# A graph network kernel: edge columns in blocks of 1, 2, eleven times 4, and 2 groups

**Profiler page.** One profiled execution on the slowest core, in us unless ns is written; L12 is line 12 of the kernel. 1 busy time (PEld: TensorE's weight loads), 2 busy tenths in 40 slices (PEclk: granted clock), 3 DMA queues, 4 the chain that ended last, 5 costly groups with the idle time before them and its releaser, 6 DMA issues.

```text
span 9090.9 us, 69233 instructions
## 1 busy us (share of the span) xinstructions
PE 6191.5 (68%) x20977; PEld 2676.8 (29%) x20986; DVE 4835.3 (53%) x6600; ACT 2520.0 (28%) x3945; POOL 3542.7 (39%) x3839
## 2 busy tenths in 40 slices
PE   3976985432178878867676767675675689999950
PEld 1433432221033322222222222222344544444420
DVE  4562331122254445578686768686465646666640
ACT  1652331110032211111111111111321156666630
POOL 3777745464523333153444434343603500000026
PEclk9997887755599989888787888787787889999975
DMA  2004557786753387779798989798502400000000
GB/s 78 8 13 151 205 197 74 65 65 59 50 123 68 59 193 225 217 205 275 203 260 217 254 216 260 216 259 183 40 12 21 11 14 14 14 14 14 10 19 18
DMA packets 529270, 1044.74 MB, mean 115 GB/s; under 512 B 100271, under 2 KB 273795, under 8 KB 528516
## 3 DMA queue, kind: packets, MB, share of 16 engines
q1 hardware_dynamic: 411588, 965.27, 29.5%
q0 software_dynamic: 117312, 75.04, 21.1%
HBM read 825.32 MB, written 215.21 MB: 114 GB/s over the span
## 4 chain that ended last, share of the span: by engine, by line
PE 41%; DMA 19%; POOL 12%; DVE 11%; issue 11%; ACT 5%; SPq 1%; POOLq 0%; DVEq 0%; ACTq 0%
POOL gathered L717 7%; DMA blocks<-net 5%; PE ps L847 4%; PE ps L1264 4%; DMA gathered<-table,idx_slot 4%; DMA ring<-net 3%; PE ps L909 3%; PE ps L929 3%; POOL pair_slot L717 2%; DMA x_block<-x_sp 2%; DMA x_sp<-x_block 2%; PE ps L1026 2%; PE ps L1027 2%; POOL out_dram L831 2%; PE ps L1031 1%
## 5 line engine op out<-in xcount | busy, mean ns | idle before, releaser
L717 POOL DMA_INDIRECT gathered<-table,idx_slot x2288 | 2227.7, 974 | 1728.8 <-DVE ring L2015 738.4
L2015 DVE TENSOR_TENSOR ring<-ring,ps 128x1024 f32<-128x1024 f32 x780 | 935.4, 1215 | 276.5 <-DMA ring<-net 248.1
L847 PE MATMUL ps<-mats,gathered 128*128 128x128 f32 x1092 | 218.0, 336 | 1059.2 <-DMA gathered<-table,idx_slot 901.0
L929 PE MATMUL ps<-ring,mats 128*32 128x512 f32 x3120 | 613.6, 700 | 199.4 <-DVE ring L2015 124.9
L847 PE MATMUL ps<-mats,w 128*128 128x128 f32 x1404 | 283.2, 350 | 504.0 <-DVE w L2467 257.0
L826 POOL COPY idx_slot<-idx_run_end 128x16 int32<-128x16 int32 x13 | 2.6, 198 | 1561.4 <-SPq L699 1544.9
L710 POOL COPY idx_slot<-idx_row 128x16 int32<-128x16 int32 x143 | 31.2, 218 | 1260.5 <-SPq L504 1137.1
L847 PEld LDWEIGHTS ps<-mats,gathered 128*128 128x128 f32 x1092 | 153.4, 170 | 1246.0 <-DMA gathered<-table,idx_slot 974.8
L2081 DVE SCALAR_TENSOR_TENSOR blocks<-ps,bias,ring 128x512 f32<-128x512 f32 x300 | 224.5, 748 | 381.9 <-PE ps L1031 381.7
L909 PE MATMUL ps<-ring,mats 128*32 128x512 f32 x832 | 377.9, 635 | 62.9 <-DVE scan L1922 49.1
L1264 PE MATMUL ps<-w,en 128*128 128x512 f32 x832 | 398.2, 637 | 0.0
(11 more groups left out here) (278 smaller groups left out, 12982.7 us busy)
## 6 DMA issues: line engine op xcount, KB each, us to landing
ring<-net SPq DMA_DIRECT2D x988, 512.0 KB, 6.2
blocks<-net SPq DMA_DIRECT2D x260, 512.0 KB
net<-ring SPq DMA_DIRECT2D x208, 512.0 KB, 2.9
table<-w SPq DMA_DIRECT2D x195, 256.0 KB, 2.9
gathered<-table,idx_slot POOLq DMA_INDIRECT x2496, 3.7
x_sp<-x_block SPq DMA_DIRECT2D x117, 256.0 KB, 5.8
x_block<-x_sp SPq DMA_DIRECT2D x117, 256.0 KB, 5.6
d_block<-d_sp SPq DMA_DIRECT2D x104, 256.0 KB, 6.2
```

What stands on the lines that cost most here:

```text
L717: pool.indirect_dma_start(dests(k), None, rows, bass.IndirectOffsetOnAxis(ap=dst[:, k:k + 1], axis=0)).then_inc(done, 16)
L847: last = nc.tensor.transpose(dst[:, k * P:k * P + P], src[:, k * P:k * P + P], mat["ident"])
L929: last = mm(message[t * D:t * D + D, :], adders[2 * m + c], ring[slot][:, c * W:c * W + W], start=(m == 0 and c == 0), stop=(m == PAIRS // ...
L2015: v.tensor_tensor(pair, pair, state, ALU.mult).then_inc(sig["pr"][S_], 1)
```

**Starting point.**

- median of three runs: 9074.09 us (9073.46 to 9093.71)
- profiled execution, own time: 9092.69 us
- its span, first to last instruction: 9090.9 us
- busy in the span: PE, DVE, POOL, ACT: 6191.5, 4835.3, 3542.7, 2520.0 us
- mean granted TensorE clock: 0.837 of full speed
- read from memory, written: 825.32 MB, 215.21 MB

**Task.**

```
x = x + sage(h)        # two layers; mean-free sums of neighbours, 32 -> 64 -> 32
x = x + gcn(h)         # three layers with degree norms, 32 -> 128 -> 128 -> 32
x = x + mpnn(h)        # w_e = relu(e @ en1.T) @ en2.T  (32 x 32 for each edge); six steps of
                       #   m = relu(segment_sum(out[src] @ w_e, dst) + bias);  out = gru(m, out)
x = x + relations(h)   # two layers, a weight matrix for each of 8 relations, mixed by 4 truth values
```

**Change tried.** Shorter blocks at both ends, and a new order at two places.

W becomes 128, the unit of padding, and WB = 512 is the width of tiles. The edges are now padded to 49 groups (6272 columns), and `block_sizes` cuts them in 14 blocks: 1, 2, eleven times 4, and 2 groups. All instructions on edges get the width of their block (`fit`, `col`, `blk`, `wd`, `tl`), counts of semaphores follow the sizes, and a matrix piece of a short block is 128 or 256 KB, out of a row of 4 KB in `net`. The node stage keeps its sizes under new names (LANES, WB).

P5 goes over to the column order with the ring of 8. In the GRU passes block 0's destination cell stands ahead of its source cell on TensorE, ScalarE and VectorE; ScalarE first waits until the whole table has landed, since its cells write tiles that the table is stored from. The later blocks keep their order. The core of the diff:

```diff
-W = 512
-Q = W // P
+W = P
+WB = 512
+Q = WB // P
 T = 4
...
-CHAINS = 2
+LANES = 2
+CHAINS = LANES * WB // W
...
-        before[key] = self.base[key] + per * blocks
+        starts = [sum(counts[:i]) for i in range(blocks + 1)] if counts else [per * i for i in range(blocks + 1)]
+        self.base[key], self.uses[key] = before.get(key, 0), starts
+        before[key] = self.base[key] + starts[blocks]
...
-        return i * self.uses[key][0] + (self.base[key] + sub)
+        return self.uses[key][i] + (self.base[key] + sub)
...
+def block_sizes(groups):
+
+    ramp = [1, 2] if groups > 2 * Q else []
+    rest = groups - sum(ramp)
+    return ramp + [Q] * (rest // Q) + ([rest % Q] if rest % Q else [])
+
...
+    SIZES = block_sizes(EC // P)
+    EB = len(SIZES)
+    q_of = lambda i: SIZES[i]
+    wd = lambda i: q_of(i) * P
+    tl = lambda i: q_of(i) * T
+    col_of = lambda i: sum(SIZES[:i]) * P
...
         def matrix_load(q, i, k):
 
-            if q is p_["P5"]:
-                return (i * PAIRS + k) % RING, (i * PAIRS + k) // RING
-            n = [p_[name] for name in GRU_PASSES].index(q) * EB * PAIRS + i * PAIRS + k
-            return n % WIDE, n // WIDE + len(range(n % WIDE, EB * PAIRS, RING)) * (n % WIDE < RING)
-
-        by_quarter = [(t, m) for t in range(T) for m in range(PAIRS // T)]
+            n = [p_[name] for name in MESSAGE_PASSES].index(q) * EB * PAIRS + i * PAIRS + k
+            return n % WIDE, n // WIDE
...
         def col(i):
-            return bass.ts(i, W)
+            return bass.ds(col_of(i), wd(i))
 
         def blk(t, i):
-            return t[:, bass.ts(i, W)]
-
-        def summed(u, par):
-
-            return pA[u] if u == S_ else G[par][D_]
+            return t[:, bass.ds(col_of(i), wd(i))]
+
+        def fit(t, i):
+            return t[:, 0:wd(i)]
+
+        def gathered_by(blocks, par):
+
+            passes, more = divmod(blocks, halves(EB)[par])
+            return 16 * T * (passes * sum(SIZES[par::2]) + sum(SIZES[par::2][:more]))
+
+        def summed(u, par, i):
+
+            return fit(pA[u], i) if u == S_ else fit(G[par][D_], i)
...
 
-                t, m = (by_quarter if q is p_["P5"] else by_column)[k]
+                t, m = by_column[k]
                 n, (slot, _) = i * PAIRS + t * (PAIRS // T) + m, matrix_load(q, i, k)
-                if q is p_["P5"]:
-                    sp.wait_ge(sig["rd"][S_], q.n("rd", S_, i, k) + 1 - RING + CREDIT)
-                elif q is p_["P6"] and i == 0 and k < WIDE:
-                    sp.wait_ge(sig["rd"][S_], q.n("rd", S_, 0) + CREDIT)
-                else:
-                    sp.wait_ge(sig["rd"][S_], q.n("rd", S_, i, k) + 1 - WIDE + CREDIT)
+                sp.wait_ge(sig["rd"][S_], q.n("rd", S_, i, k) + 1 - WIDE + CREDIT)
                 settle(sp)
-                sp.dma_start(ring[slot], net[n:n + 1, :, :].rearrange("a p f -> p (a f)")
+                sp.dma_start(ring[slot][:, 0:2 * wd(i)], net[n:n + 1, :, 0:2 * wd(i)].rearrange("a p f -> p (a f)")
                              ).then_inc(dma["ld_w"][slot], 16)
...
-                nc.gpsimd.tensor_copy(dst[:], index[:, bass.ds(i * TILES, TILES)]).then_inc(s_slot, 1)
+                nc.gpsimd.tensor_copy(dst[:, 0:tl(i)], index[:, bass.ds(tb(i), tl(i))]).then_inc(s_slot, 1)
                 pool.wait_ge(s_slot, i * per + (base + sub + 1))
                 settle(pool)
-                for k in range(TILES):
+                for k in range(tl(i)):
...
 
-            def conv_step(q, i):
-                return {0: lambda: conv_head(q, i), 5: lambda: conv_norm(q, i, centre), 7: lambda: conv_norm(q, i, variances),
-                        12: lambda: conv_norm(q, i, scales), 14: lambda: conv_lin(q, i), 15: lambda: copies(q, i, 0)}
-            for run in conv_step(q, 0).values():
-                run()
+            conv_head(q, 0)
+            for stage in (centre, variances, scales):
+                conv_norm(q, 0, stage)
+            conv_lin(q, 0)
+            copies4(q, 0)
             for i in range(EB):
-                edge_messages(q, i, conv_step(q, i + 1) if i + 1 < EB else {})
+                more = i + 1 < EB
+                if more:
+                    conv_head(q, i + 1)
+                edge_sums4(q, i, 0)
+                if more:
+                    conv_norm(q, i + 1, centre)
+                edge_sums4(q, i, 1)
+                if more:
+                    conv_norm(q, i + 1, variances)
+                edge_sums4(q, i, 2)
+                if more:
+                    conv_norm(q, i + 1, scales)
+                    conv_lin(q, i + 1)
+                    copies4(q, i + 1)
+                edge_sums4(q, i, 3)
             tables("T5", "P5")
 
...
+            def bank_read(q, kind, u, i):
+
+                if (u, i) == (D_, 0):
+                    return
+                if u == D_ or i == 1:
+                    pe.wait_ge(sig[kind][S_], q.n(kind, S_, i - (u == S_)) + 1 + CREDIT)
+                else:
+                    pe.wait_ge(sig[kind][D_], q.n(kind, D_, max(i - 1, 0)) + 1 + CREDIT)
 
...
 
             for k, name in enumerate(GRU_PASSES):
                 q = p_[name]
-                gru_head(q, 0)
-                for u in SPACES:
+                for u in (D_, S_):
+                    if u == S_:
+                        gru_head(q, 0)
                     gru_reset(q, u, 0)
                     gru_update(q, u, 0)
                     gru_hidden(q, u, 0)
...
+            def message_in(q, u, i):
+                act.wait_ge(sig["head"][u], q.n("head", u, i) + 1 + CREDIT)
+                f(fit(w[0][u], i), summed(u, i % 2, i), ACT.Relu, bias=one_col("conv_b")).then_inc(sig["m"][u], 1)
+
+            def cell(q, u, i):
+                act.wait_ge(sig["gr"][u], q.n("gr", u, i) + 1 + CREDIT)
+                act.wait_ge(sig["u1"][u], q.n("u1", u, i) + CREDIT)
+                f(fit(w[1][u], i), fit(pB[S_], i), ACT.Sigmoid, bias=one_col("r")).then_inc(sig["r"][u], 1)
+                act.wait_ge(sig["gz"][u], q.n("gz", u, i) + 1 + CREDIT)
+                act.wait_ge(sig["u2"][u], q.n("u2", u, i) + CREDIT)
+                f(fit(w[2][u], i), fit(both_z, i), ACT.Sigmoid, bias=one_col("z")).then_inc(sig["z"][u], 1)
+                gru_new(q, u, i)
+
             for k, name in enumerate(GRU_PASSES):
                 q = p_[name]
                 for i in range(EB):
-                    for u in SPACES:
-                        act.wait_ge(sig["head"][u], q.n("head", u, i) + 1 + CREDIT)
-                        f(w[0][u][:], summed(u, i % 2), ACT.Relu, bias=one_col("conv_b")).then_inc(sig["m"][u], 1)
-                    for u in SPACES:
-                        act.wait_ge(sig["gr"][u], q.n("gr", u, i) + 1 + CREDIT)
-                        act.wait_ge(sig["u1"][u], q.n("u1", u, i) + CREDIT)
-                        f(w[1][u][:], pB[S_], ACT.Sigmoid, bias=one_col("r")).then_inc(sig["r"][u], 1)
-                        act.wait_ge(sig["gz"][u], q.n("gz", u, i) + 1 + CREDIT)
-                        act.wait_ge(sig["u2"][u], q.n("u2", u, i) + CREDIT)
-                        f(w[2][u][:], both_z, ACT.Sigmoid, bias=one_col("z")).then_inc(sig["z"][u], 1)
-                        gru_new(q, u, i)
+                    if i:
+                        for u in SPACES:
+                            message_in(q, u, i)
+                        for u in SPACES:
+                            cell(q, u, i)
+                    else:
+                        for b in range(ROWS):
+                            stored(act, "st_tab", b, p_[f"T{5 + k}"].last("st_tab", b) + 1)
+                        for u in (D_, S_):
+                            message_in(q, u, i)
+                            cell(q, u, i)
                 tables(f"T{6 + k}")
...
-                return {1: lambda: conv_sum(q, i), 2: lambda: conv_scale(q, i), 4: lambda: conv_add(q, i),
-                        8: lambda: norm_variance(q, space, i), 9: lambda: norm_root(q, space, i),
-                        10: lambda: norm_refine(q, space, i), 13: lambda: norm_apply(q, space, i, hb)}
+                return {0: lambda: conv_sum(q, i), 1: lambda: conv_scale(q, i), 2: lambda: conv_add(q, i),
+                        8: lambda: norm_variance(q, conv_space, i), 9: lambda: norm_root(q, conv_space, i),
+                        10: lambda: norm_refine(q, conv_space, i), 13: lambda: norm_apply(q, conv_space, i, [fit(x, i) for x in conv_out])}
             for run in conv_step(q, 0).values():
                 run()
             for i in range(EB):
-                edge_messages(q, i, conv_step(q, i + 1) if i + 1 < EB else {})
+                column_messages(q, i, conv_step(q, i + 1) if i + 1 < EB else {})
             tables("T5", "P5")
 
...
-                for run in (*gru_step(q, 0).values(), *own_step(q, 0).values()):
+                steps = gru_step(q, 0)
+                for run in (steps[0], steps[15], own_step(q, 0)[3], steps[8], steps[10], steps[11]):
                     run()
```

571 lines of the change are left out of this document (269 added, 302 removed).

**Outcome.** Run time went down by 5.2%.

The changed kernel takes 8611.05 us (median of 8 runs, 8594.03 to 8621.22) where the kernel before takes 9082.62 beside it (8 runs): a ratio of 0.9479, with 95% interval 0.9469 to 0.9490. The forecast was 8624. The profiled execution went from 9092.7 us to 8613.2, 479.5 less, where the sum said 450 less. But the 479.5 do not come from where the sum put them.

What follows compares the result with a forecast made beforehand. No single owner of the chain: POOL, engine chains, TensorE (P5), or VectorE and DMA both nearly full (P6 to P10). Terms -56, -111, -155, -128 make -450; 9092.7 less 450 and 18.6 gives 8624 us, range 8535 to 8715.

Steps and rivals of the forecast that it cites:

- set-up and P0: Start of kernel: fewer indirect DMAs, P0 beginning 38 us earlier, cheaper short blocks; together -56 us.
- P4: Pass P4: 39.8 us a block, short blocks at 0.45 to 0.6 of that; -14 us.
- P13: Last pass, paced by POOL: 12 indirect DMAs of 1.28 us fewer, one more block end; -13 us.
- Rival C: Every pass with a chain: a short block costs as much as a full one; 9112 us, chance 0.03.
- the 2.1 us that a short load was to keep: Short blocks' 128 and 256 KB loads: by the skill's rule, no cheaper than full ones; 59 us more in six passes.
- the ramp in the GRU passes: P6 to P10: small first blocks 1, 2, then 4 groups, and fewer groups; 31 us a pass, -155 for five.
- Block 1 at 30 and block 2 at 56: Start of a GRU pass: us after the first gather when these blocks begin, with three groups done by 56.
- one of my signs of being wrong: Any pass: short blocks costing more than two thirds of full ones would show the forecast wrong.
- the price of three groups in the other passes: Passes outside P5 to P10: short blocks priced at 0.4 (one group) and 0.6 (two) of a full block.
- P11's own terms: P11, 380 us: 22 of gathers become 8, 13 blocks of 27.4 become 11 plus 15, 19, 19; -16.
- P5's block: P5: column order cuts a block from 46.1 to 38.5 us; the pass goes from 663 to 535, -128.
- a second sign of being wrong: P5: VectorE waiting longer than 8 us a block would show the forecast wrong.

Runs made afterwards that it cites:

- column order alone: Kernel before with only P5's edge sums put in the column order of P6 (52 groups, 13 equal blocks, source cell first): 0.9940 of before.
- a flat one with the new first cells: Changed kernel with 12 blocks of 4 groups, then 1, in place of the short first blocks; destination cell still first: 0.9467 of before.
- the flat kernel: Changed kernel with 12 blocks of 4 groups, then 1, and block 0's source cell first again: 0.9477 of before.

**Why the prediction was right or wrong.**

The total came right by luck, as errors of both signs cancel. The table has differences in us, from one first gather to the next, in the profiled executions. The last three columns take the change apart: column order alone against before (another chip, same program in the other passes), three groups fewer, and the ramp (both pairs on one chip). Each cell comes from single executions, and the same P1 and P2 take 667 us in one run and 691 in another, so a few us in a cell mean nothing. The last three columns, in which the new first cells do not stand, add up to -516 and not to -479.

| stretch | forecast | measured | column order | 3 groups fewer | ramp |
|---|---|---|---|---|---|
| set-up and P0 | -56 | -67 | | -65 | -1 |
| P1, P2 | -30 | -75 | | -76 | -8 |
| P3, T3 | -18 | -37 | | -34 | 0 |
| P4 | -14 | -14 | | -23 | +10 |
| P5 | -128 | -102 | -65 | -35 | -5 |
| P6 to P10 | -155 | -102 | | -129 | -3 |
| P11, relations, nodes | -36 | -66 | | -59 | -9 |
| P13 | -13 | -16 | | -17 | +2 |
| sum | -450 | -479 | -65 | -438 | -13 |

*What held.* P13, and the node stage (1493 us for 1494 from its first matmul to P13's first gather). P4 came out to the microsecond by luck: the same P4 takes 525 to 534 us from run to run. P0's first matmul at 710.5 (forecast 717) and its edge network done at 1309 (1320). TensorE is no longer P5's bound; the first multiply of a GRU pass at 13.4 us (16); full GRU blocks at 33 (eleven from 67.8 to 428.5 us of P7: 32.8). Rival C, a short block as dear as a full one, has gone for the kernel as a whole, and with it the 2.1 us that a short load was to keep by it: half-size loads cost 48.4 us of engine time a MB (0.434 x 3200 / 28.69) where full ones cost 42.8, so 256 KB cost 13% more a byte and not twice as much. Loads of 128 KB were not priced. The Trainium skill (DMA: Bandwidth & Descriptors, Rules for kernel authors) asks for 1 MiB or more for the most bandwidth, and says that under 64 KB one pays mostly overhead. The 13% at 256 KB agree with that; that a short load keeps the time of a long one was my own reading of it, and wrong.

*What failed: the ramp in the GRU passes (-155 forecast, -102).* "Block 1 at 30 and block 2 at 56" measured 35 and 68. Block 1, two groups, took 32.5 us, as much as a full block, and block 0, one group, 22; in P5 they took 35 and 31, where a full one takes 41. At the start of these six passes rival C is close to what happened, and one of my signs of being wrong, short blocks at more than two thirds of full ones, came true. Two terms of that step were mis-sized: the rows of block 2 reach TensorE at 45 us where I had 40, and from head to first multiply it is 23 us where I took 16, since the cell's steps stand at fixed places among block 1's multiplies and these wait for loads that stand behind the head (read from the trace; taking sums ahead of the head moved the wait and did not remove it). Of my 33 us a pass, 10 were this start (block 2 at 56, where the old order stands at 66) and the rest three groups less work. The groups alone brought 26 (489 to 463); ramp and new first cells together brought nothing: a pass of the changed kernel takes 467, as a flat one with the new first cells does.

*What failed: the price of three groups in the other passes (-167 forecast, -275 measured, of which the flat kernel has 274).* I priced three short blocks at 0.4, 0.6 and 0.6 of a full one and so saved 0.4 of a block a pass, where by columns it is 0.75. (P11's own terms come to 18 less, not to 16.) The same three groups, flat, save 33 to 40 us in each of P1, P2 and P3 with T3, more than the whole block of 29.5 in P1 and P2. Away from the starts of P5 to P10 short blocks cost by columns, hardly by instructions: with three short blocks in place of one, the ramp's stretches lie within 10 us of the flat kernel's. Why P1 and P2 gain more than a block was not tried; their x blocks wait behind gathers, and that wait may shrink too.

*What failed: P5's block (-128 forecast, -102).* 38.5 forecast, 40.8 measured (ten steps from block to block); 91 of my 128 us were this (7.6 x 12), and the column order alone measured 65, from 45.8 to 41.5 a block. VectorE's waits in 320 us of eight blocks (waited us, times, longest):

```profile
DVE ring L2027 <- DMA ring<-net: 63.4, 25, 5.0
DVE w L2395 <- PE ps L870: 20.9, 8, 3.4
DVE w L1940 <- PE ps L870: 17.6, 9, 2.6
```

Head and scales cost 2.6 and 2.2 us a block, as forecast (2 and 2); the variances 0.1 (3), but the ring costs 7.9, which I had not in the sum of VectorE's waits. The three rows make 13 us a block, so a second sign of being wrong, more than 8, came true too. And block 2 began at 83, not at 69: the ramp again.

*Where I could have seen it.* The earlier trace rows show the DMA engines 91% busy in P7. I called both engines nearly full and then counted what a start is worth as if the rest of the pass would keep its distance. With traffic as the bound, the part of the change to price first was the bytes that go: 3 of 52 groups, 5.8% of the 7490 us that the passes with edges last (101 to 7284, and 310 for P13), is 432 us. That one line comes near the measured 438, in part by luck: the share that went is 5 to 6% in P5 and the GRU passes, but 10% in P1 and P2 and 4 to 7% elsewhere. My pass-by-pass working spread it over a ramp.

**What to carry to other kernels.**

Before pricing a new order, price the padding: work that goes saved about its share here (5.8% of the columns) in the passes that are bound by traffic or by issue, with the ramp or without it. A short first block brings the first multiply forward, but the second and third still need their own rows; ask when the first *full* block starts and how much is done by then, not when the first instruction runs. And a total that comes out right says nothing of its terms: take the parts apart on the chip.

**What the hardware showed that was not expected.**

In the GRU passes a gather's packet takes 0.23 us of a DMA engine when the gathers are spread over the multiplies, and 0.40 when they are issued in the first half of a block; the core's traffic falls from 264 to 217 GB/s, and a pass goes from 467 to 529 us. In P5 the same edit takes a packet from 0.19 to 0.25, and the pass gets no longer.

TensorE's granted clock in P5 fell from 0.97 to 0.72 in the middle of the pass in the changed kernel, where it is busy for 53 of 100 us and waits mostly for VectorE (the levels are 1.2 and 2.4 GHz; the stretch mixes them). What that costs was not tried:

```profile
3200.00:3300.00 100.00, 52.65 (x268) 19.39 (x260) 63.60 (x87) 11.68 (x22) 36.35 (x41) 0.72 0.82 255
```
